# GpSimd's add of the exponentials of a key tile waits for VectorE's add of the same tile

### Which function is being tuned?

```python
q, k = rope(x @ Wq_q), rope(x @ Wk);  v = x @ Wv;  gate = x @ Wq_gate
scores = einsum('bkgsd,bktd->bkgst', q, k) / sqrt(64)
attn   = softmax(scores, axis=-1)                 # over 2048 keys
out    = einsum('bkgst,bktd->bkgsd', attn, v)
x = layernorm(x + (out * silu(gate)) @ Wo)
h = bitlinear(x, w_fc) + g * (x @ v.T @ fast_b.T @ u.T)
x = layernorm(x + bitlinear(relu(h)**2, w_proj))
```

### Which lines change?

GpSimd's add of a key tile gets one more wait: for the semaphore `sum_b`, which VectorE raises when its own add of that tile has ended. Nothing else is altered; VectorE's add still waits for the exponentials and for its own add before.

```diff
-        def add_exponentials(eng, ops, b, c, k, hd, summed):
+        def add_exponentials(eng, ops, b, c, k, hd, summed, after=None):
 
             p, t = k // STEPS, k % STEPS
             n = (b * UNITS + c * PAIRS) * STEPS + k
             cols = slice(hd * CHUNK, (hd + 1) * CHUNK)
+            if after is not None and t >= 1:
+                eng.wait_ge(after, done(n + 1))
             total, part = acc[:, p % 2, cols], probs[:, k % RING, cols]
             if t == 1:
                 eng.wait_ge(probs_ready, done(n + 1))
...
                 def emit(c, k):
                     p, t = k // STEPS, k % STEPS
-                    add_exponentials(pool, nc.gpsimd, b, c, k, 0, sum_a)
+                    add_exponentials(pool, nc.gpsimd, b, c, k, 0, sum_a, sum_b)
```

### What did one profiled run look like?

One profiled execution on the slowest core, in us unless ns is written; L12 is line 12 of the kernel. 1 busy time (PEld: TensorE's weight loads), 2 busy tenths in 40 slices (PEclk: granted clock), 3 DMA queues, 4 the chain that ended last, 5 costly groups with the idle time before them and its releaser, 6 DMA issues.

```text
span 1859.4 us, 26038 instructions
## 1 busy us (share of the span) xinstructions
PE 1713.8 (92%) x6902; PEld 944.3 (51%) x6902; DVE 1502.4 (81%) x2159; ACT 733.8 (39%) x895; POOL 1062.7 (57%) x764
## 2 busy tenths in 40 slices
PE   5699999999999999999878999999999999999996
PEld 3454444444444444447744544444444444454585
DVE  5688888888888888757858888888888888887577
ACT  2144444444344444444422444434443444434442
POOL 0566666666566665664334666656665666657432
PEclk9899999999999999999979999999999999999998
DMA  4600000000000000010042000000000000000001
GB/s 164 155 22 22 22 22 22 21 21 21 22 21 21 21 19 1 1 74 24 24 123 67 22 22 22 22 22 21 21 21 22 21 21 21 18 1 1 24 23 46
DMA packets 36658, 59.75 MB, mean 32 GB/s; under 512 B 6368, under 2 KB 17008, under 8 KB 36032
## 3 DMA queue, kind: packets, MB, share of 16 engines
q1 hardware_dynamic: 36544, 58.50, 12.1%
HBM read 20.07 MB, written 4.19 MB: 13 GB/s over the span
## 4 chain that ended last, share of the span: by engine, by line
PE 61%; DVE 17%; issue 14%; POOL 3%; DMA 2%; SPq 1%; DVEq 1%; ACT 1%; POOLq 0%; ACTq 0%
PE ob L562 17%; PE mx L531 11%; PE sc L547 9%; PE sc L550 8%; DVE maxp L1032 8%; PE misc L506 6%; DVE acc L322 3%; PE mx L660 3%; POOL acc L322 2%; DMA acc<-in_x 1%; PE misc L573 1%; DVE maxp L1176 1%; PE ob L675 1%; PE misc L675 1%; PE sc L627 1%
## 5 line engine op out<-in xcount | busy, mean ns | idle before, releaser
L322 POOL TENSOR_TENSOR acc<-acc,probs 128x512 f32<-128x512 f32 x448 | 625.1, 1395 | 370.9 <-ACT probs L819 346.0
L819 ACT ACTIVATE probs<-sc 128x1024 f32<-128x1024 f32 x512 | 522.6, 1024 | 642.0 <-PE sc L550 633.8
L1032 DVE TENSOR_REDUCE maxp<-mx 128x1 f32<-128x512 f32 x936 | 614.4, 677 | 186.8 <-PE mx L531 182.5
L322 DVE TENSOR_TENSOR acc<-acc,probs 128x512 f32<-128x512 f32 x448 | 516.1, 1152 | 26.3 <-ACT probs L819 25.7
L562 PE MATMUL ob<-probs,v_sb 128*64 128x512 f32 x2048 | 501.1, 610 | 0.5 <-ACT probs L819 0.5
L531 PE MATMUL mx<-kab,qa 128*128 128x512 f32 x936 | 403.9, 452 | 58.9 <-DVE maxp L1032 58.9
L547 PE MATMUL sc<-qa,kab 128*128 128x512 f32 x1024 | 325.6, 399 | 0.1
L550 PE MATMUL sc<-qb,kab 65*128 65x512 f32 x1024 | 321.7, 395 | 0.0
L531 PEld LDWEIGHTS mx<-kab,qa 128*128 128x128 f32 x936 | 175.3, 187 | 278.0 <-issue 133.0
L562 PEld LDWEIGHTS ob<-probs,v_sb 128*64 128x64 f32 x2048 | 124.6, 136 | 241.0 <-issue 227.2
L547 PEld LDWEIGHTS sc<-qa,kab 128*128 128x128 f32 x1024 | 192.2, 189 | 53.4 <-issue 17.5
(11 more groups left out here) (126 smaller groups left out, 1435.5 us busy)
## 6 DMA issues: line engine op xcount, KB each, us to landing
qa<-high_sb SPq DMA_DIRECT2D x128, 128.0 KB, 2.3
qb<-low_sb SPq DMA_DIRECT2D x64, 128.0 KB, 2.3
tables_sb<-in_tables SPq DMA_DIRECT2D x34, 128.0 KB, 2.4
xT_sb<-in_xT SPq DMA_DIRECT2D x2, 2048.0 KB, 9.5
acc<-in_x SPq DMA_DIRECT2D x8, 512.0 KB, 4.3
out_y<-acc SPq DMA_DIRECT2D x8, 512.0 KB, 3.2
rot_sb<-raw_sb SPq DMA_DIRECT2D x72, 32.0 KB, 1.9
probs<-in_tables SPq DMA_DIRECT2D x4, 512.0 KB, 3.9
```

The lines of the kernel that those rows point to most:

```text
L322: ops.tensor_tensor(total, total, part, ALU.add).then_inc(summed, 1)
L819: nc.scalar.activation(probs[:, k % RING, :].rearrange("p (h n) -> p h n", h=2), sc[:, 2 * (k % 2):2 * (k % 2) + 2, :], ACT.Exp, scale=flo ...
L1032: nc.vector.tensor_reduce(maxp[:, p % 2, column:column + 1], mx[:, j % 2, :], AX_X, ALU.max)\
```

### How fast was the old version?

| | before |
|---|---|
| time, median of 3 runs | 1856.97 us (1852.95 to 1857.33) |
| span of the profiled execution | 1859.4 us |
| TensorE matmuls busy | 1713.8 us (92%) |
| VectorE busy | 1502.4 us (81%) |
| GpSimd busy | 1062.7 us (57%) |
| ScalarE busy | 733.8 us (39%) |
| GpSimd's adds of exponentials (L322) | 448 of 1395 ns |
| VectorE's adds of exponentials (L322) | 448 of 1152 ns |
| VectorE's reductions in the loop (L1032) | 936 of 677 ns |
| chain that ended last | PE 61%, DVE 17%, issue 14%, POOL 3% |

### What happened to the run time?

New time over old: 0.9739, so faster.

| | before | after |
|---|---|---|
| time, median | 1856.03 us (4 runs, 1852.95 to 1857.33) | 1806.48 us (4 runs, 1804.58 to 1809.06) |
| ratio | | 0.9739, 95% interval 0.9721 to 0.9756 |
| span of the profiled execution | 1859.4 us | 1802.7 us |
| VectorE busy | 1502.4 us | 1413.0 us |
| GpSimd busy | 1062.7 us | 1002.2 us |

A forecast was written before the change was run, and what follows sets the result against it. VectorE was taken to limit the attention loop as much as TensorE. Of 1.8 us saved per unit about 1.4 reach the end, over 32 units 45 us, giving 1812 us, between 1760 and 1858, with 0.73 for faster.

The forecast's parts named there:

- VectorE as a limit of the loop: Attention loop: VectorE limits as much as TensorE, busy 512.6 of 600 us; time taken off it shortens the loop in part.
- Which tiles: VectorE's adds: even tiles' come free of GpSimd, odd tiles' meet about 0.6 us left of GpSimd's add.
- Nine tiles: VectorE's nine adds per unit outside tiles 7 to 12: about 0.2 us saved each, 1.8 us a unit.
- Tiles 7 to 12: VectorE's adds where GpSimd also has the rotary products and the gate: said to change little.
- Which add of GpSimd: GpSimd starts when the exponentials arrive, so is usually in its add (1283 ns) when VectorE comes to its own.
- How much reaches the end: Per unit of 47 us, about 1.4 of the 1.8 us saved; 32 units give 45 us.
- The way to a slower kernel: Second half of each unit: exponentials wait for late GpSimd at the ring; net loss 0.6 us per unit, 1876 us; slower 0.14.

### Why was the prediction right, and where its terms were off?

The forecast was 1812 us; the kernel took 1806.48 us, 2.6% less than before.

**Main cause.** VectorE's add of exponentials reads two operands from SBUF, and it is stretched while GpSimd works beside it: 0.67 us alone, 1.15 us on average and, from 200 to 800 us, up to 1.65 us before the change. The attention loop goes through 32 units of 16 key tiles; GpSimd was usually a tile ahead and in its next add when VectorE reached an even tile. The wait holds GpSimd back until VectorE has passed, and VectorE's 448 adds became 87.4 us shorter (1152 to 957 ns). The run that shows it: with VectorE's add replaced by a one-operand maximum of the same size, which takes 674 ns whatever GpSimd does, the kernel took 1777.7 us without the wait and 1774.9 us with it. There the wait is worth 2.8 us instead of 49.6, within the uncertainty. It is not the width of the write: VectorE's operation that writes 128x512 but reads one operand from SBUF and one from PSUM took 672 to 689 ns, 32 times out of 32 with GpSimd busy beside it throughout. Nor is it a re-timing of the ring of four slots for exponentials: over the whole kernel they waited for GpSimd's adds 7.6 us before and 4.7 us after.

The Trainium skill's page "SBUF — State Buffer", section "Who interferes with whom", has this rule: an instruction of VectorE with two SBUF inputs contends with a GpSimd instruction that reads SBUF, one with at most one SBUF input, outside VectorE's two-port modes, does not. The trace agrees: 674 ns for the one-operand read beside GpSimd, 1152 ns on average for the two-operand add.

**VectorE as a limit of the loop: right.** The prediction read from the waits between VectorE and TensorE that microseconds taken off VectorE come back in part. The chain that ended last moved from 17% to 11% VectorE and from 61% to 72% TensorE.

**Which tiles: right for even and odd, wrong for tiles 7 to 12.** It said that with the wait the adds of even tiles come free of GpSimd, and that those of odd tiles meet what is left of GpSimd's add. Tiles 2, 4, 6 and 14 fell from 1497, 1271, 1366 and 1536 ns to 750, 742, 710 and 796 ns; tile 15 rose from 693 to 1312 ns. Nine tiles (1 to 6 and 13 to 15) were priced at 1.8 us a unit and gave 1.9 us. Tiles 7 to 12, where GpSimd has its rotary and gate products, were said to "change little". They gave another 0.9 us a unit, and with the wait left out at tiles 7 to 13 the kernel took 1824.65 us, a gain of 32.3 us. That is the term that was mis-sized: 2.8 us a unit less in VectorE's adds, not 1.8.

**Which add of GpSimd: missed.** The prediction had GpSimd start with the exponentials and be in its add of the same tile. By the records it was the next tile's for 164 us of the overlap and the same tile's for 90 us. With the wait moved one tile back, which still allows the same tile's, the kernel took 1809.84 us, so nearly the whole gain comes from stopping GpSimd from getting a tile ahead. Holding VectorE for the same tile's add changed nothing (1856.49 us), because GpSimd was already past it.

**How much reaches the end: too high.** 1.4 of 1.8 us (78%) were to reach the end; it was 49.6 of 87.4 us (57%). A unit, which the prediction put at 47 us, went from 45.8 to 44.1 us. The share is smaller where much is taken off: 32.3 of 48.4 us (67%) with the wait at eight tiles, 47.6 of 65.6 us (73%) with the wait one tile back, 57% with the change, and 79 of 203 us of VectorE's busy time (39%) with the one-operand read, where VectorE waits for TensorE and the chain is 79% TensorE. The overlooked 0.9 us and the share that was too high nearly cancel, and that is luck: the time came out only 5.5 us from the forecast.

**The way to a slower kernel: not taken.** It was that a late GpSimd is still adding when the ring comes round, so that the exponentials wait for it. From 200 to 800 us GpSimd idled 186.3 us for VectorE's add, and over the whole kernel the exponentials waited 4.7 us for GpSimd's adds, less than the 7.6 us before.

### What carries over to other kernels?

When two engines do the same work side by side and one of them is near the limit, compare the fastest and the median of its instruction (here 667 and 1161 ns), and see in the timeline what the other engine did during the slow ones. If the other engine has idle time, make it wait so that it follows rather than leads. Let the engine with slack be the one that waits: holding the limiting engine at four tiles of sixteen cost 7% here and separated the adds at two of them. Take the share of the saving that reaches the end from what waits for what, and expect it to fall as the next limit comes near.

### What did the runs show that had not been expected?

- What an add of VectorE costs depends on what is left of GpSimd's instruction when it begins, and not on all the time that the two ran together. In 430 of the 480 adds of the trace before, GpSimd was already in an instruction. Their length lies close to a straight line: 0.59 us and 0.95 us for each us that this instruction had left. The add at 615.11 us is one of them: GpSimd's add (614.53 to 615.81 us) had 0.70 us left, and it took 0.58 us more than the 0.67 us of a clean one. In the 18 adds where VectorE came first, GpSimd's records lie beside them for 0.62 us on average, and they took 0.69 us. So it is the one that comes second that pays. A line through all 480 adds over the whole time together gives only 0.58 us per us, because that time includes GpSimd's next instruction, which stands beside VectorE's add without lengthening it. The same section of the Trainium skill's page "SBUF — State Buffer" calls the port pair that the two engines share "an exclusive lock". The trace agrees: 0.95 us for each us left, and 0.69 us where VectorE came first.
- GpSimd pays too when it comes second: its adds of tile 2, which ran into VectorE's add of tile 1, took 1539 ns on average before and 1274 ns after.
- A wait of VectorE for GpSimd's add of the next tile, at 4 of 16 tiles, cost 131 us, 4.1 us for each of the 32 units. It was expected to cost 38 us at most, since VectorE's add had ended on average 0.25 to 0.3 us after GpSimd's anyway at tiles 2, 4 and 6. In its place VectorE stood idle 4.1 us a unit ahead of these adds, and TensorE's clock was at half speed for 189 us instead of 79 us, which explains at most 55 us of the 131 (an estimate from these stretches). The rest was not taken apart.
